# Summing the weighted values of short attention by products with the identity

## The edit

The weights operand (`prodV`) and the moving operand (the identity) stay, and so do the accumulation in PSUM, the order and the waits. The flag that makes each matmul a transpose is left out, so it is an ordinary fp32 product with the identity.

```diff
@@ sum_pv
                     for t in range(s + 1):
                         ins = pe.matmul(pO[:, a * P:(a + 1) * P], prodV[a][:, t, :], ident[:, :],
-                                        start=(t == 0), stop=(t == s), is_transpose=True)
+                                        start=(t == 0), stop=(t == s))
                     ins.then_inc(pv_used, 1)
```

## The program it belongs to

```python
# hidden_states: S=16, B=256, H=128; 16 heads of 8, 8 key/value heads, 8 experts, top 2
ln1 = _ln(hidden_states, ln1_weight, ln1_bias)
q, k, v = split(ln1 @ qkv_weight.T)              # k and v repeated for pairs of heads
scores = jnp.einsum('sbhd,tbhd->bhst', q, k) / jnp.sqrt(jnp.float32(HEAD_DIM))
attn = softmax(where(causal, scores, NEG))
attn_out = jnp.einsum('bhst,tbhd->sbhd', attn, v).reshape(S, B, H)
hidden_after_attn = hidden_states + attn_out @ proj_weight.T
x = _ln(hidden_after_attn, ln2_weight, ln2_bias).reshape(-1, H)
probs = softmax(x @ router_weight)               # then top 2 of 8 experts, each with a capacity
moe = ...                                        # gelu(x_e @ moe_w1) @ moe_w2, weighted, summed per token
return hidden_after_attn + moe
```

## Where the time went without the edit

| what | value |
|---|---|
| median of 3 runs | 1169.25 us (1164.84 to 1169.34) |
| profiled execution, its own time | 1168.34 us |
| its span in the trace | 1166.6 us |
| TensorE (PE) busy | 874.2 us, 75% |
| VectorE (DVE) busy | 787.4 us, 67% |
| ScalarE (ACT) busy | 420.4 us, 36% |
| GpSimd (POOL) busy | 462.5 us, 40% |
| mean granted TensorE clock | 0.859 of full speed |

### One profiled run, no edit

How to read it: one execution, slowest core, us unless ns; L and a number is a source line. 1 busy time by engine, 2 the same in 40 slices (tenths; PEclk the granted TensorE clock), 3 DMA queues, 4 the chain that set the end, 5 groups by cost and what they waited for, 6 DMA issues and landing times. The chain is left out here.

```text
span 1166.6 us, 22773 instructions
## 1 busy us (share of the span) xinstructions
PE 874.2 (75%) x6923; PEld 680.9 (58%) x6923; DVE 787.4 (67%) x2385; ACT 420.4 (36%) x796; POOL 462.5 (40%) x500
## 2 busy tenths in 40 slices
PE   2876778429999904679999999687676852999991
PEld 1544556419999902346666666354354641999991
DVE  5489799525555576668888888448969952555554
ACT  1834232212222202525555555483423221222220
POOL 1000287644555581424333333200018765455551
PEclk9978778759999966959999999797877775999996
DMA  8997011012332241531111111000001101233226
GB/s 145 175 239 189 9 33 58 27 40 84 88 86 64 70 144 28 166 106 58 57 56 56 56 56 31 2 0 1 1 8 33 54 17 44 79 87 81 66 70 216
DMA packets 116882, 83.96 MB, mean 72 GB/s; under 512 B 18286, under 2 KB 106070, under 8 KB 115280
## 3 DMA queue, kind: packets, MB, share of 16 engines
q1 hardware_dynamic: 98400, 66.08, 22.4%
q0 software_dynamic: 9216, 12.40, 3.4%
q10 hardware_dynamic: 9200, 4.66, 1.5%
HBM read 42.74 MB, written 46.73 MB: 77 GB/s over the span
## 5 line engine op out<-in xcount | busy, mean ns | idle before, releaser
L701 POOL DMA_INDIRECT queue<-Z,put_at x128 | 174.7, 1365 | 311.8 <-DVE put_at L492 275.8
L964 POOL DMA_INDIRECT answers<-prodQ,answer_at x160 | 156.4, 978 | 171.5 <-DVE prodQ L940 126.0
L899 ACT ACTIVATE prodQ<-pair 128x1024 f32<-128x1024 f32 x80 | 81.9, 1024 | 261.4 <-PE pair L861 261.4
L861 PE MATMUL pair<-prodQ 128*128 128x256 f32 x640 | 159.0, 393 | 2.8 <-ACT prodQ L899 1.5
L871 PE MATMUL bank<-prodQ 128*128 128x128 f32 x1280 | 155.7, 275 | 0.0
L1147 DVE TENSOR_REDUCE kT<-bank 128x3 f32<-128x384 f32 x256 | 134.9, 553 | 30.2 <-PE bank L1139 23.8
L871 PEld LDWEIGHTS bank<-prodQ 128*128 128x128 f32 x1280 | 149.3, 192 | 0.1
L1385 POOL TENSOR_SCALAR_AFFINE_SELECT prodV<-prodV 128x512 f32<-128x512 f32 x128 | 81.5, 637 | 140.9 <-ACT prodV L1510 140.7
L908 DVE TENSOR_SCALAR prodQ<-bank,lnp 128x256 f32<-128x256 f32 x80 | 43.5, 544 | 138.3 <-PE bank L850 138.3
L861 PEld LDWEIGHTS pair<-prodQ 128*128 128x128 f32 x640 | 119.9, 198 | 18.2 <-ACT prodQ L899 2.3
L1510 ACT ACTIVATE prodV<-pair 128x768 f32<-128x768 f32 x128 | 103.4, 810 | 56.6 <-PE pair L1412 56.4
(11 more groups left out here) (198 smaller groups left out, 1739.1 us busy)
## 6 DMA issues: line engine op xcount, KB each, us to landing
queue<-blank SPq DMA_DIRECT2D x2, 5280.0 KB, 36.2
prodQ<-queue SPq DMA_DIRECT2D x80, 132.0 KB, 2.5
answers<-blank SPq DMA_DIRECT2D x2, 4096.0 KB, 29.6
prodQ<-in_L_ffn_moe_w_dram SPq DMA_DIRECT2D x32, 256.0 KB, 3.0
prodQ<-q_parts SPq DMA_DIRECT2D x33, 128.0 KB
V<-answers SPq DMA_DIRECT2D x16, 256.0 KB, 6.9
kT<-answers ACTq DMA_DIRECT2D x16, 256.0 KB, 7.9
q_parts<-kT SPq DMA_DIRECT2D x16, 192.0 KB, 2.5
```

What stands on the lines that cost most here:

```text
L701: pool.indirect_dma_start(queue, bass.IndirectOffsetOnAxis(ap=put_at[:, j, k:k + 1], axis=0), Z2[:, j, :], None, bounds_check=E * CAP - 1, ...
L861: ins = pe.matmul(st_ps[b][:, :, :].rearrange("p a c -> p (a c)")[:, f * CH:(f + 1) * CH], w1s[u][:, f * P:(f + 1) * P], xeT[b], start=Tru ...
L899: act.activation(hidden[q % 2].rearrange("p a b -> p (a b)"), st_ps[q % 2][:, :, :].rearrange("p a c -> p (a c)"), ACT.Gelu).then_inc(h_re ...
L964: pool.indirect_dma_start(answers, bass.IndirectOffsetOnAxis(ap=answer_at[q % NCH][:, a:a + 1], axis=0), ye[q % 2][:, a * D:(a + 1) * D], ...
```

## Expected

VectorE was taken to set the pace in the two short-attention stages, largely hiding TensorE's loop work. The sum was 1169 + 7 (tail) + 8 (loop) = 1184 us; 1183 us was predicted, range 1171 to 1200 us.

## Measured

The edit cost 1.4% of the run time.

The changed kernel takes 1182.49 us (median of 4 runs, 1179.19 to 1183.71) against 1167.05 us before (4 runs, 1160.37 to 1169.34). The ratio is 1.0145, with a 95% interval of 1.0114 to 1.0176: 15.4 us slower by the medians. The ratios in this text are estimated from the fast runs and are not quotients of medians; that quotient is 1.0132 here.

What follows compares the result with a forecast made beforehand.

Steps and rivals of the forecast that it cites:

- The price of a product: Sums in both short-attention stages: an fp32 product takes 0.22 us against 0.11 per transpose, 62 us more TensorE time over 544.
- The tail: End of each half: the last 32 sums, 4.85 us with nothing beside them, grow by 3.6 us; 7 us over both.
- The loop: Short-attention loops: plain iterations hide the extra; 1 to 2 us show after each routing batch, 4 us per half, 8 in all.
- The strongest way to the other side: The loop hides its share; fuller TensorE holds 2.4 GHz, so faster reductions and last sums pay for the tail: 1167 us.

## Afterwards

### Why the prediction was nearly right, and which term missed

The main cause: an fp32 product with the identity goes through TensorE as two records where a transpose is one, so each of the 544 blocks takes 0.22 us of TensorE instead of 0.11 us at the full clock. It costs time where VectorE has to wait for it: 9.2 us in the last sums of the two halves, where TensorE works alone, and some 6 us inside the loops, most of it at one place of each. In the trace 26 records of products took 3.07 us where the 13 transposes of the same blocks took 1.58 us. With every block transposed twice in place of the product the kernel took 1179.26 us against 1165.88 us before (ratio 1.0121), so it is the doubled number of records that costs. The changed kernel took 1182.49 us, 15.4 us more than before. 1183 us was predicted, by a sum that started from 1169 us and added 15 us. That 15 us met 15.4 us is luck in part: one term of the sum was 2.2 us too small and the other 2.0 us too large.

**The price of a product.** The prediction took 0.22 us from the expert layers' fp32 products and 0.11 us from the transposes. That held: 3.07 us for 26 records is 0.118 us each, and two of them 0.24 us with the pipeline's run-out in it; 60 records in a row took 6.96 us, 0.23 us for two. The Trainium skill, "FP8 and Floating Point Precision", section "TensorE Precision Notes", says that a true fp32 product goes four times through the array. As an estimate from that page, with one cycle taken for each column, 4 x 128 columns at 2.4 GHz are 213 ns; the trace agrees, with 0.22 to 0.23 us for a product.

**The tail, 7 us predicted.** The step was that the last 32 sums of each half stand alone on the path and grow by 3.6 us each. The mechanism was right: with products in these sums alone the kernel took 1173.67 us against 1165.88 us, ratio 1.0075 (1.0053 to 1.0096). The size was too small. The sums grew from 5.00 to 9.02 us in the first half and from 4.99 to 10.20 us in the second, 9.2 us together. The prediction priced the extra at the full clock, as if the time at the lower level stayed what it was. At 0.112 us each the 64 records more are 7.2 us, as predicted. But the lower level covered 2.7 us of these sums in both halves before, and 3.4 and 5.9 us after; as an estimate from these, 3.9 us more at half the speed lose 2.0 us. Before the change the clock fell some 4 us ahead of the last sums; in the changed kernel it was still full when the router products ahead of them began (8 records took 1.06 us in the first half, 1.88 us before) and fell 0.9 us ahead of them or just as they began. What decides how long the lower level lasts there stays open: it lasted 5.5 us in the second half with products in the last sums alone and 5.9 us with products everywhere but there.

**The loop, 8 us predicted.** The step was that a plain iteration hides the extra work, and that 1 to 2 us show after each of the three routing batches of a half, where TensorE has to catch up, 4 us per half. This is the step that failed: its number came near, but its places did not hold. With products in all sums but the last ones the kernel took 1172.98 us, ratio 1.0072 (1.0049 to 1.0095), and after the first and the third batch next to nothing shows: VectorE's start times shift there by 0.4 us at most. Nearly all of it is at the second, in iteration 15: there the ranks stand behind the first sums of s = 12 in TensorE's order, and VectorE waits 2.9 us for them in the first half and 2.4 us in the second. With 0.7 us at s = 2 in the first half that makes 6.0 us; of the 0.7 us, some 0.5 us may not be the change's, as VectorE was 0.5 us late from there on with products in the last sums alone too. When, in the changed kernel, the ranks were put ahead of the first sums of s = 12 in that iteration alone, the wait for them vanished in both halves, though up to 0.9 us of it came back as a wait for `prodV`. The rest of what the kernel with products in all sums but the last ones lost, some 1.6 us, lay in its last sums in the second half (6.55 us instead of 4.99), which stayed longer at the lower clock level. Some 47 of the 62 us of extra TensorE work, 62 less the 15 that show, are hidden beside VectorE's work or given back by the clock.

**The clock.** The strongest way to the other side was that a fuller TensorE holds the clock and pays for the tail. The first part came true, the second did not. Between 150 and 180 us the granted clock rose from 0.74 to 0.83, between 900 and 950 us from 0.76 to 0.90, and the reductions over heads (L595) went from 67.8 to 56.1 us of busy time. TensorE's busy time grew by only 44.7 us for 62 us of extra work. But the gain falls on an engine that has slack there; the path of the loop goes through VectorE, whose busy time is 787.4 us in both.

**The sum.** 9.2 us in the tails and 6.0 us in the loop are 15.2 us; by the trace the first stage ends 7.4 us later and the second adds 7.9 us, 15.3 us, and the medians differ by 15.4 us. The profiled executions differ by only 10.8 us. In them the changed kernel regained 2.4 us between the end of the first stage and the first iterations of the second, and 2.1 us at the start of the second expert layer. Between the stages the other four kernels regained 2.3 to 2.5 us as well, against the same execution of before. At the start of the second expert layer the windows show a granted clock of 0.66 over the first 15 us before:

```profile
985.00:1000.00 15.00, 13.47 (x57) 10.78 (x58) 5.77 (x32) 3.00 (x3) 0.98 (x1) 0.66 0.25 69
```

0.84 after, at the same step of the program:

```profile
998.00:1013.00 15.00, 13.57 (x71) 11.45 (x72) 7.25 (x40) 3.07 (x3) 1.96 (x2) 0.84 0.27 78
```

and 0.65 with every block transposed twice, at that step again:

```profile
996.10:1011.10 15.00, 13.48 (x56) 10.79 (x57) 5.65 (x31) 2.87 (x3) 0.91 (x1) 0.65 0.24 69
```

Nothing of the change acts in that stretch, and about 20 us without TensorE work lie ahead of it. The kernels with products in the last sums alone and in all others regained 2.2 and 2.0 us there too; those with every block transposed twice and with the ranks ahead regained nothing, though they carry the 1088 records as well. So the doubled records do not bring the earlier rise of the clock there, and that the medians differ by 15.4 us speaks for a difference between single executions. What sets the rise in one execution stays open.

### What to carry to other kernels

Where fp32 blocks are summed and turned in one go, keep the transpose mode: it does with one record what a product with the identity needs two for. To price added TensorE work, do not spread it over the stage: look for the stretches in which TensorE works alone, and in the loop for the one result that the pacing engine awaits behind the lengthened block in TensorE's own order. Do not price such a stretch wholly at the full clock when a pause lies ahead of it: here the last sums ran at half of it for 2.7 to 6.0 us, and that moved with the kernel and the half.

### What the runs showed of the hardware

The granted clock stays at its full level while TensorE does nothing but fp32 transposes, and rises within such a run. With every block transposed twice and no product in the sums, the clock was 0.98 between 180 and 195 us and 1.00 between 195 and 210 us, against 0.94 and 0.84 with single transposes and 0.99 and 1.00 with products. Other work of TensorE stands between the transposes there, but not in the sums of s = 14, where 60 transposes took 6.77 us and the clock was 1.00 throughout. Of the last 64 of the first half, which took 8.48 us, the first 2.7 us ran at 0.50, right behind router products, and the rest at 1.00. The Trainium skill, "TensorE: Matmul & The Clock Gate", section "Part 4: PE-mode transpose", says that the full clock does not engage for transposes. The measurement differs here for fp32 128x128 blocks, and it decides.

A short run of work behind a pause does not always meet the rise of the clock at the same point: the same 64 records of products took 8.91 to 10.27 us in three kernels and both halves, and 9.02 and 10.20 us in the two halves of the changed kernel alone, with 3.4 and 5.9 us at the lower level. A spread of over 1 us on the path is thus there without any difference in the work itself.
